# Graph attention over sorted edges: supersteps of 128 edges in place of 256, three banks for the sums

**Trace summary.** The page is one execution under the profiler, slowest core; times in us unless marked ns, Lnnn a source line. Parts: engine busy times, 40 slices in busy tenths (PEclk is TensorE's granted clock), DMA queues, the critical chain, the costliest instruction groups (busy, mean ns, idle before and its releaser), DMA issues. The chain is left out here.

```text
span 2016.9 us, 43979 instructions
## 1 busy us (share of the span) xinstructions
PE 1417.5 (70%) x10525; PEld 1048.1 (52%) x10525; DVE 1337.2 (66%) x4322; ACT 956.2 (47%) x2875; POOL 1113.7 (55%) x1189
## 2 busy tenths in 40 slices
PE   3725777777777777777777765600663999999997
PEld 2524555555555555555555544400562666666665
DVE  7925777777776777777777755699973444554444
ACT  2425665665665666665665645244681122111221
POOL 2047777777777777777777774077703233322211
PEclk9966888788888888788888887855555999999999
DMA  5234444444444444444444479110389123323300
GB/s 175 75 89 110 112 110 109 110 110 109 109 110 110 110 110 110 110 109 110 110 109 109 110 88 81 19 44 0 97 204 221 41 93 94 95 79 98 101 8 7
DMA packets 160089, 196.93 MB, mean 98 GB/s; under 512 B 83383, under 2 KB 123816, under 8 KB 159832
## 3 DMA queue, kind: packets, MB, share of 16 engines
q0 software_dynamic: 51184, 142.39, 29.0%
q1 hardware_dynamic: 108360, 52.67, 10.7%
q10 hardware_dynamic: 416, 0.66, 0.1%
HBM read 164.51 MB, written 33.90 MB: 98 GB/s over the span
## 5 line engine op out<-in xcount | busy, mean ns | idle before, releaser
L558 POOL DMA_INDIRECT G<-table,ei x888 | 845.9, 953 | 291.1 <-issue 226.7
L691 PE MATMUL bank<-G,oh 128*128 128x264 f32 x1776 | 610.1, 495 | 150.7 <-DVE G L878 148.3
L691 PEld LDWEIGHTS bank<-G,oh 128*128 128x128 f32 x1776 | 404.1, 244 | 249.7 <-issue 166.1
L906 DVE TENSOR_TENSOR acc<-acc,bank 128x264 f32 x444 | 188.9, 425 | 181.1 <-PE bank L691 147.5
L878 DVE TENSOR_TENSOR G<-G,bank 128x1024 f32<-128x1024 f32 x222 | 268.8, 1211 | 0.4 <-ACT bank L579 0.4
L1421 ACT ACTIVATE G<-bank,b1s 128x465 f32<-128x465 f32 (+1 forms) x128 | 85.5, 668 | 386.7 <-PE bank L1394 386.7
L1364 POOL DMA_INDIRECT out<-ohT,ti x64 | 67.7, 1058 | 319.7 <-DVE ohT L1474 312.5
L608 ACT ACTIVATE dist<-iota_n,drel 128x128 bf16<-128x128 f32 x740 | 223.7, 387 | 0.0
L575 ACT COPY scm<-G 128x96 f32<-128x96 f32 x74 | 26.7, 361 | 339.2 <-DMA G<-table,ei 339.2
L592 ACT COPY ohT<-bank 128x768 bf16<-128x768 bf16 x148 | 110.9, 800 | 47.7 <-PE bank L660 45.2
L1439 DVE COPY oh<-bank 128x512 f32<-128x512 f32 x32 | 20.7, 686 | 168.2 <-PE bank L1384 168.1
(11 more groups left out here) (238 smaller groups left out, 2742.4 us busy)
## 6 DMA issues: line engine op xcount, KB each, us to landing
G<-table,ei POOLq DMA_INDIRECT x888
acc<-in_L_ffn_w SPq DMA_DIRECT2D x8, 1024.0 KB, 7.5
ei<-in_ed SPq DMA_DIRECT2D x444, 4.0 KB
table<-hrow SPq DMA_DIRECT2D x49, 132.0 KB, 1.7
rows_d<-acc SPq DMA_DIRECT2D x7, 899.5 KB
rows_d<-x_sb SPq DMA_DIRECT2D x7, 896.0 KB
x_sb<-in_x SPq DMA_DIRECT2D x4, 1536.0 KB, 15.3
out<-x_sb SPq DMA_DIRECT2D x6, 896.0 KB
```

The lines of the kernel that those rows point to most:

```text
L558: pool.indirect_dma_start(G[:, r, j * ROW:(j + 1) * ROW], None, table, bass.IndirectOffsetOnAxis(ei[:, r, j, 0:1], 0)).then_inc(s_g[r], 16)
L691: mm = pe.matmul(bAG[u % 2][:, 0:ROW], oh[:, r % 2, j, :], G[:, r, j * ROW:(j + 1) * ROW], start=(s == 0), stop=(s == SUB - 1))
L906: dve.tensor_tensor(a, a, bAG[u % 2][:, 0:ROW], ALU.add).then_inc(d_acc, 1)
```

**Old kernel.**

- time, median of 3 runs: 2017.89 us (2017.79 to 2020.14)
- profiled execution, its own time: 2018.67 us
- profiled execution, span: 2016.9 us
- TensorE busy (matmul): 1417.5 us, 70%
- VectorE busy: 1337.2 us, 66%
- GpSimd busy: 1113.7 us, 55%
- ScalarE busy: 956.2 us, 47%
- gathers of the edge loop: 888, mean 953 ns
- sums added to `acc`: 444, mean 425 ns

**Task.**

```python
h = (x @ W).reshape(N, H, C)                       # N=6250, H=8, C=32
alpha = leaky_relu(a_src[src] + a_dst[dst], 0.2)   # one number per edge and head
amax = segment_max(alpha, dst, N)
ex = exp(alpha - amax[dst])
denom = segment_sum(ex, dst, N)
out = segment_sum(h[src] * (ex / denom[dst])[:, :, None], dst, N)
```

**Patch.** A superstep becomes 128 edges (`SUB` = 1) and a batch twelve of them, so a batch still has 1,536 edges and twelve gathers. There are twelve sums for a batch, each one matmul long, held in three PSUM banks in turn; the exponentials move into the bank of the spread sums. The reduction over the two halves of a superstep falls away. Schedule tables hold 7 x 128 entries in place of 4 x 128, and some buffers share memory so that all fits.

```diff
-SUB = 2
+SUB = 1
-UN = 6
+UN = 12
-NQ = 6
+NQ = 12
...
-    TS = 4 * P
-    RW = 8
+    TC = 7
+    TS = TC * P
+    RW = 16
...
-                for q in range(4):
+                for q in range(TC):
                     dve.tensor_scalar(ge[:, q, :], csi[:, :], sidf[:, q:q + 1], None, ALU.is_le).then_inc(link, 1)
...
-            blk = sb2("blk", [P, TS])
+            blk = sb2("blk", [P, TS], BF16)
...
-            bTR, bOH, bNM, bDE, bAG, bEX = bank[0], bank[1:3], bank[3], bank[4], bank[5:7], bank[7]
+            NAG = 3
+            bTR, bOH, bNM, bAG = bank[0], bank[1:3], bank[3], bank[5:8]
+            bDE, bEX = bank[4][:, 0:NJ * 16], bank[4][:, 256:256 + NJ * HEADS]
...
                     wait_for(pe, d_al, N_AL * t)
+                    wait_for(pe, d_msg, NW * t)
...
-                            wait_for(dve, d_acc, UN * t + u - 1)
+                            wait_for(dve, d_acc, UN * t + u - NAG + 1)
...
-                            mm = pe.matmul(bAG[u % 2][:, 0:ROW], oh[:, r % 2, j, :], G[:, r, j * ROW:(j + 1) * ROW],
+                            mm = pe.matmul(bAG[u % NAG][:, 0:ROW], oh[:, r % 2, j, :], G[:, r, j * ROW:(j + 1) * ROW],
                                            start=(s == 0), stop=(s == SUB - 1))
...
-                    (0, turn), (1, node_max), (2, total(0)), (0, turn_max), (2, total(1)), (2, total(2)), (0, turn_oh(0)), (0, turn_oh(1)),
-                    (2, total(3)), (1, spread), (2, total(4)), (2, total(5))])
+                    (0, turn), (1, node_max), (2, total(0)), (2, total(1)), (0, turn_max), (2, total(2)), (2, total(3)), (2, total(4)),
+                    (2, total(5)), (0, turn_oh(0)), (0, turn_oh(1)), (2, total(6)), (2, total(7)), (1, spread), (2, total(8)),
+                    (2, total(9)), (2, total(10)), (2, total(11))])
...
-                def of_superstep(t, r, n):
-                    dve.wait_ge(d_c, N_C * t + 3)
-                    dve.tensor_reduce(cm[:, :, :], cand[:, :, :].rearrange("p (u s) h -> p u h s", s=SUB), AX_X, ALU.max).then_inc(d_c, 1)
...
-                            dve.tensor_tensor(a, a, bAG[u % 2][:, 0:ROW], ALU.add).then_inc(d_acc, 1)
+                            dve.tensor_tensor(a, a, bAG[u % NAG][:, 0:ROW], ALU.add).then_inc(d_acc, 1)
...
-                    (0, edge_marks), (3, accumulate([4])), (0, scan_marks), (2, with_dst), (2, alpha), (0, one_hot(0)),
-                    (2, less_max), (3, accumulate([5])), (2, bounded), (2, blocks), (0, one_hot(1)),
-                    (1, presence), (2, weigh(0)), (2, rescale), (0, scan), (1, candidates), (1, of_superstep),
-                    (1, with_adst), (2, weigh(1)), (0, last_marks), (1, leaky), (2, accumulate([0])), (1, running), (0, last_max),
-                    (2, accumulate([1])), (1, final), (0, last_max_part(0)), (1, before), (1, node_max_part(0)), (2, weigh(2)),
-                    (0, last_max_part(1)), (1, change), (1, node_max_part(1)), (2, accumulate([2])), (0, last_max_part(2)),
-                    (1, node_max_part(2)), (0, last_max_part(3)), (1, node_max_part(3)), (2, accumulate([3]))])
+                    (0, edge_marks), (3, accumulate([8])), (0, scan_marks), (2, with_dst), (3, accumulate([9])), (2, alpha),
+                    (0, one_hot(0)), (2, less_max), (3, accumulate([10])), (2, bounded), (3, accumulate([11])), (2, blocks), (0, one_hot(1)),
+                    (1, presence), (2, weigh(0)), (2, rescale), (0, scan), (1, candidates),
+                    (1, with_adst), (2, weigh(1)), (2, accumulate([0])), (0, last_marks), (1, leaky), (2, accumulate([1])), (1, running),
+                    (0, last_max), (2, accumulate([2])), (1, final), (0, last_max_part(0)), (1, before), (2, weigh(2)), (2, accumulate([3])),
+                    (1, node_max_part(0)), (0, last_max_part(1)), (1, change), (2, accumulate([4])), (1, node_max_part(1)), (2, accumulate([5])),
+                    (0, last_max_part(2)), (1, node_max_part(2)), (2, accumulate([6])), (0, last_max_part(3)), (1, node_max_part(3)),
+                    (2, accumulate([7]))])
```

More of the change, by code:

```diff
@@ L133, in build @@
         epst = sb("epst", [P, 1])
-        etab = sb("etab", [1, NBATCH * RW], I32)
-        btab = sb("btab", [1, NBATCH * RW], I32)
+        tabs = sb("tabs", [33, NBATCH * RW], I32)
+        etab, btab = tabs[0:1, :], tabs[32:33, :]
         bbase = sb("bbase", [P, TS])
@@ L170, in build @@
             df = sb1("df", [P, NB])
[L171 to L180, removed]
+            sid = sb1("sid", [P, TC], I32)
+            sidf = sb1("sidf", [P, TC])
+            ge, gd = (ohT[:, :, :, :].rearrange("p a b c -> p (a b c)")[:, 1024 + i * 512:1024 + i * 512 + TC * NB]
+                      .rearrange("p (q n) -> p q n", q=TC) for i in range(2))
+            bs = sb1("bs", [P, TC])
+            fs = sb1("fs", [P, TC])
+            es = sb1("es", [P, TC])
+            esi = sb1("esi", [P, TC], I32)
+            bsi = sb1("bsi", [P, TC], I32)
+            bsf = sb1("bsf", [P, TC])
             XCH = 4
@@ L236, in _ @@
                           allow_small_or_imprecise_dtypes=True).then_inc(s_const, 1)
-                pool.iota(sid[:, :], [[1, 4]], base=0, channel_multiplier=4).then_inc(s_const, 1)
+                pool.iota(sid[:, :], [[1, TC]], base=0, channel_multiplier=TC).then_inc(s_const, 1)
                 pool.memset(ident[:, :], 0.0).then_inc(s_const, 1)
@@ L436, in _ @@
                 dve.tensor_tensor(df[:, 0:NB - 1], fb[:, 1:NB], fb[:, 0:NB - 1], ALU.subtract).then_inc(link, 1)
-                for q in range(4):
+                for q in range(TC):
                     dve.tensor_scalar(ge[:, q, :], csi[:, :], sidf[:, q:q + 1], None, ALU.is_le).then_inc(link, 1)
-                dve.wait_ge(link, 18)
+                dve.wait_ge(link, 21)
                 dve.tensor_reduce(bs[:, :], ge[:, :, :], AX_X, ALU.add).then_inc(link, 1)
-                dve.tensor_tensor(gd[:, :, :], ge[:, :, :], df[:, :].unsqueeze(1).to_broadcast([P, 4, NB]),
+                dve.tensor_tensor(gd[:, :, :], ge[:, :, :], df[:, :].unsqueeze(1).to_broadcast([P, TC, NB]),
                                   ALU.mult).then_inc(link, 1)
-                dve.wait_ge(link, 20)
+                dve.wait_ge(link, 23)
                 dve.tensor_reduce(fs[:, :], gd[:, :, :], AX_X, ALU.add).then_inc(link, 1)
                 dve.tensor_scalar(bsf[:, :], bs[:, :], float(NB - 1), None, ALU.min).then_inc(link, 1)
-                dve.wait_ge(link, 22)
+                dve.wait_ge(link, 25)
                 dve.scalar_tensor_tensor(es[:, :], sidf[:, :], float(STEP), fs[:, :], ALU.mult, ALU.add).then_inc(link, 1)
                 dve.tensor_copy(bsi[:, :], bsf[:, :]).then_inc(link, 1)
-                dve.wait_ge(link, 24)
+                dve.wait_ge(link, 27)
                 dve.tensor_scalar(esi[:, :], es[:, :], float(E), None, ALU.min).then_inc(link, 1)
                 dve.tensor_scalar(bsf[:, :], bsf[:, :], float(P), None, ALU.mult).then_inc(link, 1)
-                dve.wait_ge(link, 26)
+                dve.wait_ge(link, 29)
                 dve.engine_nop().then_inc(s_sch, 1)
@@ L480, in build @@
             identb = sb2("identb", [P, P], BF16)
-            adr = sb2("adr", [P, NB * HEADS])
+            adr = oh[:, :, :, :].rearrange("p a b c -> p (a b c)")[:, 0:NB * HEADS]
             adb = sb2("adb", [P, 3, NB * HEADS], BF16)
@@ L484, in build @@
             cand = sb2("cand", [P, NJ, HEADS])
-            cm = sb2("cm", [P, UN, HEADS])
             zb = sb2("zb", [P, UN, HEADS])
             zc = sb2("zc", [P, HEADS, H1])
-            blk = sb2("blk", [P, TS])
+            blk = sb2("blk", [P, TS], BF16)
             mk5f = sb2("mk5", [P, HEADS * H1 + 1])
@@ L511, in build @@
                 sem2("d_" + n) for n in "tab pre drel mk oh scan lm mk5 c mp al msg sc acc".split())
-            N_C, N_AL, N_LM, N_MP = 10, 4, 5, 4
+            N_C, N_AL, N_LM, N_MP = 9, 4, 5, 4
             NW = 3
             WJ = NJ // NW
-            bTR, bOH, bNM, bDE, bAG, bEX = bank[0], bank[1:3], bank[3], bank[4], bank[5:7], bank[7]
+            NAG = 3
+            bTR, bOH, bNM, bAG = bank[0], bank[1:3], bank[3], bank[5:8]
+            bDE, bEX = bank[4][:, 0:NJ * 16], bank[4][:, 256:256 + NJ * HEADS]
+            assert NJ * 16 <= 256 and UN % NAG == 0
             ex = bEX[:, 0:NJ * HEADS].rearrange("p (j h) -> p j h", h=HEADS)
@@ L687, in f @@
                         if s0 == 0:
-                            wait_for(pe, d_acc, UN * t + u - 1)
+                            wait_for(pe, d_acc, UN * t + u - NAG + 1)
                         for s in range(s0, s0 + PW):
                             j = u * SUB + s
-                            mm = pe.matmul(bAG[u % 2][:, 0:ROW], oh[:, r % 2, j, :], G[:, r, j * ROW:(j + 1) * ROW],
+                            mm = pe.matmul(bAG[u % NAG][:, 0:ROW], oh[:, r % 2, j, :], G[:, r, j * ROW:(j + 1) * ROW],
                                            start=(s == 0), stop=(s == SUB - 1))
@@ L803, in f @@
```

(21 more changed lines are left out.)

**After the run.** Change in run time: +4.2%.

The changed kernel takes 2103.84 us (median of four runs, 2101.28 to 2104.13) against 2017.84 us of the kernel before: a ratio of 1.0423, with a 95% interval of 1.0405 to 1.0441. It is 86 us slower. The profiled execution has a span of 2102.2 us; the 2016.9 us before it make a difference of 85.3 us to be found in the trace.

What follows compares the result with a forecast made beforehand. The prediction took VectorE to bound the edge loop: 70 batches of 16.3 us make 1,141 us, 24 us above today, plus 1 or 2 us for longer schedule tables, so 2,040 us, range 1,965 to 2,090 us.

Steps and rivals of the forecast that it cites:

- gain of fewer gathers: Edge loop, GpSimd: less padding gives 840 gathers in place of 888, worth 60 us at an unchanged pace.
- VectorE's batch: Edge loop, VectorE: busy and idle time sum to 16.3 us a batch, so VectorE takes the loop over from GpSimd.
- the loop's turn: Edge loop, VectorE: idle time where the loop turns, taken as 0.7 us of a batch.
- gaps ahead of the additions: Edge loop, VectorE: the forecast allowed some 0.3 us of a batch for remaining issue gaps.
- the reading of the block numbers: Edge loop, VectorE before the one-hots: idle time grows from 0.6 to about 1 us of a batch with twelve numbers.
- VectorE's busy time: Edge loop: rises from 11.0 to about 13.5 us of a batch, with 2.3 us for six more additions.
- The wait behind the spread: Edge loop, VectorE waiting for TensorE's sums: about 0.8 us of a batch stays, as one sum follows the maxima's spread.
- The third bank: Edge loop, TensorE's sums: with finer sums it cuts VectorE's waits from 1.9 to about 0.8 us of a batch.
- From batches to the time: Edge loop: 70 batches of 16.3 us make 1,141 us, 24 us above today's 74 batches, about 1,117 us.
- The longer schedule: Schedule tables: their greater length adds 1 or 2 us to the time.
- The other side: Edge loop: VectorE hides waits and gaps under 15.1 us of gathers; 60 us gained, 1,958 us; chance of faster 0.36.

**Why the prediction was wrong.**

The forecast was slower, 2,040 us (1,965 to 2,090), with VectorE taking the edge loop over from GpSimd's gathers at 16.3 us a batch. The direction and the mechanism held, the size didn't: the kernel took 2,103.8 us, 86 us more than before in place of 22, and lies 14 us outside the range.

**The main cause.** The change saves 48 of 888 gathers, but gives VectorE, which had only a few microseconds of a batch to spare, twelve additions of node sums for a batch in place of six. VectorE then needs 17.6 us a batch, against the 15.1 us of the gathers. With twelve sums still made but only one addition for two supersteps (into one block's rows, also where the two belong to different blocks), the kernel took 1,949.3 us, 3.5% under the kernel before, and the gathers ran unbroken at 15.1 us a batch. So the gain of fewer gathers was real, and the six extra additions, with their hand-overs, more than used it up.

**The gain of fewer gathers** was put at 60 us, four batches of 15.1 us. With the six extra additions taken away the kernel was 3.5%, about 70 us, faster than before, although its first gather began 4.8 us later (129.8 us in place of 125.0). The 60 us were there to be had; some 9 us more came of two breaks of 4.4 and 6.2 us near the end of the gathers of the kernel before, which are gone there.

**VectorE's batch, the step that failed.** It was put together as 13.5 us busy, 0.7 at the loop's turn, 1.0 for reading twelve block numbers, 0.8 of waits for sums and 0.3 of gaps, 16.3 us in all. The trace of the changed kernel shows 13.9, 0.7, 0.6, 1.1 and 1.0, and 0.3 us of small gaps that the sum had left out: 17.6 us, 1.3 us more than the sum. The term furthest off is the gaps ahead of the additions, 0.7 us too small. Each addition finds its destination by a register and waits for an earlier addition and for its sum; the waits that the profile lays to TensorE aside, VectorE stood idle ahead of additions for 0.4 us of a batch with six of them, which is already more than the 0.3 us allowed for twelve, and for 1.0 us with twelve. The operation that prepares the register, 57 ns long, stands in VectorE's queue once for each addition (source views of the additions, before and changed):

```profile
L906 DVEq FUSED_REGOPS  x444: 57/57/57, 177.7 to 1307.0; - x148
```

```profile
L907 DVEq FUSED_REGOPS  x840: 57/57/57, 181.6 to 1395.6; - x168
```

Where six more additions, without a register, were put between the waits and the additions of the kernel before, the gaps ahead of the additions shrank to 0.1 us of a batch. That points at the register, but VectorE had more work there as well, so what fills these gaps isn't settled: no run parts the register from the waits. The idle time at the reading of the block numbers was no longer with twelve than with six, so the 0.4 us added for that was wrong the other way. VectorE's busy time was put 0.4 us too low; no run parts that term further.

**Work or hand-overs?** Both. With six more additions put into the kernel before, next to its own and with no new hand-over, the time rose by 37 us and a batch from 15.1 to 15.7 us: work alone takes the pace from the gathers. With twelve additions of 8 columns in place of 264, the changed kernel took 1,992 us and 15.9 us a batch: the hand-overs, with what an addition costs whatever its width, are too slow for the gathers as well. The Trainium skill, page "Perfetto Trace Analysis", section "Optimizing Scalar/DVE Operations", gives each VectorE operation an overhead for its data access, which depends on the memory it reads or writes, and says that grouping operations into larger ones can help where the engine is saturated. The runs agree: an addition of 8 columns still took 168 ns, where one of 264 took 428 ns, and halving the number of additions was worth more than narrowing all twelve.

**The wait behind the spread** was allowed for with 0.8 us of a batch, as the part of the waits that finer sums and a third bank wouldn't end. It measured 1.1 us. Putting two sums ahead of the spread in TensorE's list almost ended it (54.5 to 7.8 us of 900) and took 49 us off, to 2,054.5 us. That is over half of the loss of 86 us, but not all of it: VectorE then waited for almost nothing that another engine makes, and still took 16.8 us a batch.

**TensorE's clock** had no term in the sum. From 300 to 700 us the clock granted was 0.83 of full speed before and 0.78 after, a mean that lies between its two levels, and from 300 to 1,200 us the matmuls of the sums took 496 and then 542 ns each. It isn't the main cause: with one addition for two supersteps the clock was 0.80, lower than before the change, and the kernel was the fastest of all. What part the clock had in the 1.1 us of waits for sums isn't known.

**Banks.** The third bank was expected to help. With two banks for the sums and one of their own for the exponentials, the changed kernel took 2,135 us, 30 us more, so the third bank gave some 30 us more than sharing the other one cost. The Trainium skill, page "Perfetto Trace Analysis", section "Matmuls", advises rotating independent groups through different banks, so that reading one overlaps the next. Both of these kernels rotate their sums so, and the traces agree that this is where a bank more helps: TensorE's weight loads waited 256.5 us of 900 for an addition to free a bank with two and 95.1 us with three.

**From batches to the time.** The sum took 70 batches of VectorE's length against 74 of the gathers'. With the measured 17.6 us that would be 1,232 us against 1,117, a loss of 115 us, yet the loop grew by 84 us only (first gather to last addition, 1,182 to 1,266 us). The loop before outlasts its 74 batches by 65 us: its gathers take 1,126 us from the first to the last, and 56 us of work follow them. The changed one outlasts its 70 by 34 only: VectorE begins its first addition 53 us after the first gather, and ends its last one 1,214 us after that, so that the 58 us behind the last gather are already counted in VectorE's batches. This error alone would have made the forecast too slow; it hid part of the one above, and that the forecast missed its range by no more than 14 us is luck to that extent. The longer schedule was put at 1 to 2 us; the first gather began 4.3 us later, behind twelve loads of edges in place of six.

**The other side**, GpSimd staying the bound at 1,958 us, is what the kernel does once the additions are halved (1,949 us), but not what this change does.

**What to carry to other kernels.**

Smaller pieces that cut padding on the engine that sets the pace bring more operations for each batch to the next engine; set those against the next engine's real slack, busy time and in-order gaps together, before counting the gain. An addition that is handed over from another engine costs the work that goes with its width, a part that an addition of 8 columns still costs (168 of 428 ns here), and the gap ahead of it. And once an in-order engine sets the pace, the order of work in its producers' lists counts too: moving two sums ahead of the spread gave 49 us.

**What the runs showed of the hardware.**

- An addition of 128x264 took 428 ns and one of 128x8, its eight columns 33 apart, took 168 ns: the 256 columns fewer saved 260 ns, and two fifths of the time stayed.
- Additional VectorE work can take the place of idle time: with six more additions in the kernel before, VectorE's busy time grew by 2.0 us of a batch and the batch by 0.6 us. Of 900 us, its waits for sums fell from 112.9 to 77.7 us, the idle time at the register reads from 35.6 to 18.0 us, and the other gaps ahead of the additions from 21.9 to 5.3 us.
- VectorE idles about 2.9 us ahead of its first operation in each turn of the hardware loop (37.5 us in 13 turns in the changed kernel, 42.3 us in 15 before), whether a batch has six or twelve supersteps; in the other kernels it was 2.5 to 3.2 us.
- Loading twelve block numbers into registers took 0.85 us in VectorE's queue and loading six took 0.81 us (medians); 0.6 us of a batch showed as idle time in both kernels.
